# A two-layer graph kernel on one core: scatter matrices made in the iteration that multiplies them, and one pipeline stage less

## The chip, the core and the metric

The kernel runs on one core of a Trainium2 chip. The metric is device time in microseconds (us) of one execution; lower is better. The core's engines are TensorE (PE in the profile, with PEld for its weight loads), VectorE (DVE), ScalarE (ACT), GpSimd (POOL) and SyncE (SP). Each runs its own list of instructions in order and waits on semaphores for the others. SyncE and ScalarE issue plain DMA transfers, GpSimd issues gathers by index lists (indirect DMA); all transfers run on the same 16 DMA engines.

## The reference

Inputs: `x` and `item` (10000 x 128), a sparse adjacency matrix `adj` stored densely (10000 x 10000 f32, 400 MB, about 0.02% of it and the diagonal nonzero, values 0.05 to 1), three 128 x 128 weights and two biases.

```python
def layer0(user, item, adj, W_item, b_item, W_user, b_user):
    return relu(adj @ (item @ W_item.T + b_item) + user @ W_user.T + b_user)
def layer1(H, A, W):
    s = sum(A, axis=1) ** -0.5
    return relu((s[:, None] * A * s[None, :]) @ H @ W)
x1  = layernorm(x + layer0(x, item, adj, ...))
out = layernorm(x1 + layer1(x1, adj, W1))
```

## The kernel before

The 10000 rows are 79 tiles of 128 rows (the last has 16). `adj` is read once. SyncE loads each tile in four pieces of 128 x 2500 f32 into a ring of seven (`load`, line 484 on); a piece may be overwritten when ScalarE has taken its signs and, for the piece with the tile's diagonal, when VectorE has read the diagonal (`own_diagonal`). The loads stand in one queue, so a piece that waits holds up those behind it.

The stream's loop has one iteration per tile on each engine, plus `STAGES` more to drain it (`ITERS = NT + STAGES`). In iteration i, tile i is loaded and folded, and older tiles go through later steps. What the steps do, in the order of a tile's life:

- `sign` (ScalarE, line 946): signs of a piece, and their sum per row. `fold` (TensorE, line 710): the signs of 20 column blocks, times powers of two, are summed into one 128 x 500 mask of which columns hold an entry.
- `find` (VectorE, lines 1139 to 1168): decodes the mask into at most 16 column numbers per row; `offsets` (TensorE, 719 to 723), `row_steps` (VectorE, 1126 to 1132), `entry_fields` (TensorE, 729) and `entries` (VectorE, 1176 to 1195) turn them into lists of up to 3 x 128 entries of the tile: row, column, address. The last instruction of `entries` writes `rel` (line 1195), the addresses' base.
- `gather_items` (GpSimd, 636 to 648): two small additions (`vix`, `tile_base`), three gathers of 128 single values of `adj` into `vraw`, and three gathers of 128 item rows into `G`. Rings of three.
- `scatter` (VectorE, 1202 and 1207): masks the values into `vall`, and from rows and values makes three 128 x 128 scatter matrices `M`. `aggregate` (TensorE, 738): `M` times `G`, summed over the three lists.
- `add_diagonal` (VectorE, 1217), `transpose_agg` and `transpose_x` (TensorE, 757 and 749), `project` (TensorE, 764 to 766), `residual` (VectorE, 1222 to 1226), a square root on ScalarE (1015), `norm` (VectorE, 1231 and 1232): layer 0's row tile `x1` and the scale of the second layer. `transpose_x1`, `multiply_W1` (TensorE, 774 and 781), `scale_y` and `store_y` (ScalarE, 960 and 955): the tile's `y`, scaled x1 times W1, goes to device memory.

The second layer needs `y` rows of all columns. Entries are sorted by column into five bands, and a unit of work is one band of two tiles (or the widest band of one tile): GpSimd gathers its 128 `y` rows (`gather_y`, line 612), VectorE makes its scatter matrix (`scatter2`, 1258), TensorE multiplies (`product`, 797), VectorE adds the result (`add_sums`, 1266 and 1270). Of 239 units, 183 are early: a planner (line 121 on) puts up to five in each iteration i, once the tiles whose `y` they need, and their own lists, are old enough (`LAST_TILE[b] <= i - 8`). Their gathers stand in `gather_early(i)`, in GpSimd's list ahead of `gather_items(i - 2)` (from i = 78 on behind it), their `scatter2` in VectorE's iteration i + 1, their sums in i + 2. The other 56 follow when the stream is over, in rounds (line 851 on for TensorE, 1401 on for VectorE), with the second norm and the stores of the result.

The order on each engine is written out by hand, tile by iteration. On VectorE, iteration i is:

```python
own_diagonal(i - 1); row_steps(i - 2); norm(i - 6)
add_sums(i - 2); scatter2(...) of early[i - 1]
find(i - 1); entries(i - 2); scatter(i - 3)
add_diagonal(i - 4); residual(i - 5); merge(...)
```

and on TensorE, with the four folds between: entry_fields(i - 2), transpose_agg(i - 5), transpose_x(i - 4), transpose_x1(i - 6), project(i - 5), aggregate(i - 4), multiply_W1(i - 6), the early products of i - 1, offsets(i - 1). `merge` collects the lists of up to eight tiles for the pair units.

Of the kernel before, what the change touches and what calls it, by code (L numbers as in the profile page):

```python
# [39 lines left out]
def gnn_kernel(nc, x, adj, item, W_item, b_item, W_user, b_user, W1, out):  # L40
# [9 lines left out]
    NT = -(-N // P)  # L50
# [22 lines left out]

    NF = 1 + NBD + 2 * SLOTS
    NFH = 1 + NBD + SLOTS
    STAGES = 9
    ITERS = NT + STAGES

    def half(b, t):
# [6 lines left out]
    merges, lo = [], 0  # L86
# [7 lines left out]
    def tiles_of(unit):  # L94
        b, n = unit
        return [n] if b == WIDE else [t for t in (2 * n, 2 * n + 1) if t < NT]
# [24 lines left out]
    units = [(WIDE, t) for t in range(NT)] + [(b, k) for b in range(WIDE) for k in range(NP)]  # L121
    early, early_sums, order = [], [], []
    for i in range(ITERS - 2):
        ready = [u for u in units if u not in order and u[0] > 0 and LAST_TILE[u[0]] <= i - 8
                 and merges[merge_of[tiles_of(u)[-1]]][1] - 1 <= i - 8]
        mates = collections.Counter(tiles_of(u)[0] // 2 for u in ready)
        ready.sort(key=lambda u: (-mates[tiles_of(u)[0] // 2], tiles_of(u)[0] // 2, WIDE - u[0], u[1]))
        now = []
        for u in ready:
            tiles_now = sorted({t for v in now + [u] for t in tiles_of(v)})  # L130
            if len(now) < EARLY and len(tiles_now) <= 2 * LSLOTS and apart(tiles_now, now + [u]):
                now.append(u)
        tiles_now = sorted({t for u in now for t in tiles_of(u)})
        now = number(tiles_now, now)
        early.append([len(order) + n for n in range(len(now))])
        order += now
        early_sums.append([(t, in_turn(t, early[i])) for t in tiles_now])
# [54 lines left out]
    with ExitStack() as ctx:  # L192
# [265 lines left out]
        def live(t):  # L458
            return 0 <= t < NT
# [234 lines left out]
        def _(pe):  # L694
# [7 lines left out]
            def fold(t, p):  # L702
                n = height(t)
                pe.wait_ge(s_sign[p], t + 1)
                if p == 0:
                    pe.wait_ge(s_mread, max(t - 1, 0))
                src = signs[(PIECES * t + p) % SIGN_RING]
                for j in range(BPP):
                    blk = p * BPP + j
                    last = nc.tensor.matmul(psM[t % 2][:, 0:CW], pow2[0:n, blk, :], src[0:n, j * CW:(j + 1) * CW],  # L710
                                            start=(blk == 0), stop=(blk == NB - 1))
                last.then_inc(s_fold[p], 1)
# [29 lines left out]
            def transpose_x(t):  # L742
                if t % XT == 0 or t == 0:
                    pe.wait_ge(s_x[t // XT % 2], landed(t // XT))
                pe.wait_ge(s_xTc, t)
                pe.wait_ge(s_aggc, t)
                pe.wait_ge(s_x1c, max(t - 2, 0))
                pe.wait_ge(s_y, max(t - 2, 0))
                nc.tensor.transpose(psX, xall[:, t, :], ident[:, :]).then_inc(s_xt, 1)

            def transpose_agg(t):
                pe.wait_ge(s_aggv, t + 1)
                pe.wait_ge(s_aggc, t)
                pe.wait_ge(s_xTc, t + 1)
                pe.wait_ge(s_x1c, max(t - 1, 0))
                pe.wait_ge(s_y, max(t - 1, 0))
                nc.tensor.transpose(psT, agg[t % 2][:, 0:D], ident[:, :])
                nc.tensor.matmul(psR, agg[t % 2][:, D:C], ident[:, :], start=True, stop=True).then_inc(s_aggT, 1)
# [56 lines left out]
            for i in range(ITERS):  # L815
                if live(i):
                    fold(i, 0)
                if live(i - 2):
                    entry_fields(i - 2)
                if live(i - 5):  # L820
                    transpose_agg(i - 5)
                if live(i):
                    fold(i, 1)
                if live(i - 4):
                    transpose_x(i - 4)
                if live(i - 6):
                    transpose_x1(i - 6)
                if live(i - 5):
                    project(i - 5)
                if live(i):  # L830
                    fold(i, 2)
                if live(i - 4):
                    aggregate(i - 4)
                if live(i - 6):
                    multiply_W1(i - 6)
                if live(i):
                    fold(i, 3)
                if i >= 1:
                    sum_chunks(i - 1)
                if live(i - 1):  # L840
                    offsets(i - 1)
                if i == NT + 3:
                    pe.wait_ge(s_idx, NT)
                    nc.tensor.matmul(bank[2][:, 0:NT * NS], ones_m[:, :], cs_all[:, :, :].rearrange("p t s -> p (t s)"),
                                     start=True, stop=True).then_inc(s_tot, 1)
# [92 lines left out]
        def _(act):  # L938
# [18 lines left out]
            def scale_y(t):  # L957
                act.wait_ge(s_W1, t + 1)
                act.wait_ge(s_x1, t + 1)
                nc.scalar.activation(zacc[:, t, :], psW, ACT.Copy, scale=scales[:, t, 0:1]).then_inc(s_y, 1)  # L960
# [18 lines left out]
            for i in range(ITERS):  # L979
                if live(i):  # L980
                    sign(i, 0)
                if i == 0:
                    for j, (dst, ps_w) in enumerate(((WiT, bank[3][:, 0:P]), (WuT, bank[5][:, 0:P]))):
                        act.wait_ge(s_wT, j + 1)
                        nc.scalar.copy(dst[:, :], ps_w).then_inc(s_wTc, 1)
                if live(i - 7):
                    scale_y(i - 7)
                    store_y(i - 7)
                    scale_x1(i - 7)
                if live(i - 2):  # L990
                    own_rows(i - 2)
                if live(i):
                    sign(i, 1)
                if live(i - 5):
                    copy_agg(i - 5)
                if live(i):
                    sign(i, 2)
                if live(i - 4) or live(i - 6):
                    act.wait_ge(s_xt, min(i - 3, NT))
                    act.wait_ge(s_x1t, max(i - 5, 0))  # L1000
                if live(i - 4):
                    t = i - 4
                    act.wait_ge(s_z, max(t - 1, 0))
                    nc.scalar.copy(xT[t % 2][:, :], psX).then_inc(s_xTc, 1)
                if live(i - 6):
                    t = i - 6
                    act.wait_ge(s_W1, t)
                    nc.scalar.copy(x1T[:, :], psX1).then_inc(s_x1c, 1)
                if live(i):
                    sign(i, 3)  # L1010
                if live(i - 5):
                    t = i - 5
                    act.wait_ge(s_var, t + 1)
                    act.wait_ge(s_x1, max(t - 1, 0))
                    nc.scalar.activation(sq[t % 2][:, :], agg[t % 2][:, D:D + 3:2], ACT.Sqrt).then_inc(s_std, 1)  # L1015
# [47 lines left out]
        def _(dve):  # L1063
# [250 lines left out]
            for i in range(ITERS):  # L1314
                if live(i - 1):
                    own_diagonal(i - 1)
                if live(i - 2):
                    row_steps(i - 2)
                if live(i - 6):
                    norm(i - 6)  # L1320
                if i >= 2 and early[i - 2]:
                    add_sums(i - 2)
                for c in early[i - 1] if i >= 1 else []:
                    dve.wait_ge(s_L2, max(c - (MRING - 1), 0))
                    scatter2(c, M2[c % MRING][:, :], s_M2)
                if live(i - 1):
                    find(i - 1)
                if live(i - 2):
                    entries(i - 2)
                if live(i - 3):  # L1330
                    scatter(i - 3)
                if live(i - 4):
                    add_diagonal(i - 4)
                if live(i - 5):
                    residual(i - 5)
                if live(i - 3) and i - 2 == merges[merge_of[i - 3]][1]:
                    merge(merge_of[i - 3])
                if NT <= i < NT + ZPARTS:

                    dve.wait_ge(s_sign[PIECES - 1], NT)  # L1340
                    dve.wait_ge(s_diag, NT)
                    z0, z1 = [len(others) * P * n // ZPARTS for n in (i - NT, i - NT + 1)]
                    nc.vector.memset(late_rows[:, z0:z1], 0.0).then_inc(s_zlate, 1)
                if i > NT:
                    room = [c for c in range(ahead, len(order)) if ready_at(c) <= i][:AHEAD]
                    build_ahead(ahead + len(room))
# [160 lines left out]
```

## Time and profile before

| | us |
|---|---|
| median of 3 runs (1313.78 to 1315.1) | 1314.94 |
| the profiled execution | 1312.53 |
| its span, from first to last instruction | 1310.9 |
| VectorE busy | 1035.4 (79%) |
| TensorE busy (matmul) | 904.3 (69%) |
| ScalarE busy | 891.5 (68%) |
| GpSimd busy | 742.8 (57%) |

The mean granted TensorE clock is 0.790 of full speed. Read the table as averages over two parts: the stream of the adjacency matrix, up to some 1100 us, in which 443 MB pass the DMA engines nearly all, and a part without loads behind it. An engine's share of the span says little on either part alone.

### The profile page before, as it was taken

How to read it: one execution, taken by the hardware profiler on the slowest of the kernel's cores; microseconds unless marked ns; L12 is line 12 of the kernel's file. 1: busy time of each engine (PE TensorE's matmuls, PEld its weight loads, DVE VectorE, ACT ScalarE, POOL GpSimd, SP SyncE). 2: the span in 40 equal slices, each digit the busy share in tenths (PEclk: the TensorE clock that was granted, in tenths of full speed). 3: DMA queues.
4: the chain of work that ended last, by engine and by line, in shares of the span. 5: the costliest groups of instructions: out<-in, count | busy, mean ns of one | idle time of the engine just before them, and what ended most of it. 6: DMA issues, size and time to landing. Idle time of an engine off the chain costs nothing. (4 is left out here: it accounts for less than half of the span.)

```text
span 1310.9 us, 20968 instructions
## 1 busy us (share of the span) xinstructions
PE 904.3 (69%) x4587; PEld 528.9 (40%) x4587; DVE 1035.4 (79%) x5383; ACT 891.5 (68%) x1288; POOL 742.8 (57%) x912
## 2 busy tenths in 40 slices
PE   3667766677766666767667767767876787858653
PEld 1234444333333333444434434434444444435442
DVE  3587787887877777888888888988899798764796
ACT  5777787877877777667887678777777777411144
POOL 1335435445354445775566757576675677566774
PEclk9688788877778898787988889887889888565555
DMA  9999999999999999999999999999999997101143
GB/s 381 405 409 408 366 400 405 391 403 409 408 386 402 395 392 391 357 367 398 403 403 388 401 379 388 397 402 405 376 397 395 394 369 225 27 20 34 41 112 88
DMA packets 111476, 443.03 MB, mean 338 GB/s; under 512 B 23664, under 2 KB 64164, under 8 KB 71348
## 3 DMA queue, kind: packets, MB, share of 16 engines
q1 hardware_dynamic: 66004, 410.46, 78.5%
q0 software_dynamic: 22816, 20.92, 5.6%
q10 hardware_dynamic: 22528, 10.25, 2.8%
q8 instruction: 43, 0.70, 0.2%
q14 instruction: 85, 0.70, 0.1%
HBM read 441.75 MB, written 10.24 MB: 345 GB/s over the span
## 5 line engine op out<-in xcount | busy, mean ns | idle before, releaser
L946 ACT ACTIVATE signs<-arena 128x2500 bf16<-128x2500 f32 (+1 forms) x316 | 721.2, 2283 | 67.9 <-DMA arena<-in_adj_dram 55.8
L710 PE MATMUL bank<-signs,pow 128*128 128x500 bf16 (+1 forms) x1580 | 490.1, 451 | 318.5 <-ACT signs L946 316.3
L710 PEld LDWEIGHTS bank<-signs,pow 128*128 128x128 bf16 (+1 forms) x1580 | 155.4, 111 | 530.7 <-ACT signs L946 373.2
L646 POOL DMA_INDIRECT G<-in_L_gnn_item_feat_dram,jall x237 | 237.5, 1002 | 72.2 <-issue 71.9
L642 POOL DMA_INDIRECT vraw<-in_adj_dram,vix x237 | 228.0, 962 | 68.7 <-issue 64.5
L636 POOL TENSOR_TENSOR vix<-rel,tile_base 128x3 uint32<-128x3 uint32 x79 | 15.3, 194 | 290.7 <-DVE vall L1202 252.8
L612 POOL DMA_INDIRECT Gy<-y_scratch,jpair x145 | 146.2, 1008 | 47.3 <-issue 41.4
L1015 ACT ACTIVATE sq<-agg 128x2 f32<-128x2 f32 x79 | 16.0, 202 | 193.0 <-DVE agg L1226 192.7
L612 POOL DMA_INDIRECT Gy<-y_scratch,jall x78 | 78.1, 1002 | 61.1 <-PE bank L797 31.8
L797 PE MATMUL bank<-Gy,My 64*128 64x128 f32 (+1 forms) x576 | 82.8, 333 | 17.4 <-DMA Gy<-y_scratch,jpair 11.5
L738 PEld LDWEIGHTS bank<-G,M 128*128 128x128 f32 x474 | 83.4, 238 | 17.5 <-issue 7.9
L797 PEld LDWEIGHTS bank<-Gy,My 64*128 64x128 f32 (+1 forms) x576 | 64.0, 218 | 43.1 <-issue 31.1
L1217 DVE SCALAR_TENSOR_TENSOR agg<-own,diag,bank 128x129 f32<-128x129 f32 x79 | 27.5, 348 | 68.0 <-PE bank L738 67.9
L738 PE MATMUL bank<-G,M 128*128 128x129 f32 x474 | 80.8, 316 | 0.0
L1207 DVE TENSOR_SCALAR M<-iota_e,rall,vall 128x128 f32<-128x128 f32 x237 | 69.5, 354 | 3.7 <-DVE vall L1202 0.6
L1126 DVE CAST fields<-bank 128x21 bf16<-128x21 f32 x79 | 13.9, 176 | 66.0 <-PE bank L723 64.4
L1139 DVE TENSOR_REDUCE low_all<-bank 128x1 f32<-128x500 f32 x79 | 52.8, 669 | 13.3 <-PE bank L710 13.3
L946 ACT ACTIVATION_READ_ACCUMULATOR signs<-arena 128x1 f32 (+1 forms) x316 | 59.0, 187 | 0.0
L966 ACT ACTIVATE arena<-arena,sq 128x128 f32<-128x128 f32 x79 | 31.7, 402 | 38.5 <-ACT arena L960 38.5
L1024 ACT ACTIVATE arena<-arena 128x128 f32<-128x128 f32 x79 | 32.5, 482 | 34.8 <-DVE arena L1393 34.8
L765 PE MATMUL bank<-WuT,xT 128*128 128x128 f32 x158 | 50.2, 410 | 0.0
L764 PE MATMUL bank<-bias,rs 2*128 2x128 f32 x158 | 46.9, 384 | 0.0
(179 smaller groups left out, 1824.1 us busy)
## 6 DMA issues: line engine op xcount, KB each, us to landing
arena<-in_adj_dram SPq DMA_DIRECT2D x312, 1250.0 KB, 16.3
own<-in_L_gnn_item_feat_dram ACTq DMA_DIRECT2D x78, 64.0 KB
y_scratch<-arena ACTq DMA_DIRECT2D x78, 64.0 KB, 8.1
arena<-in_x_dram SPq DMA_DIRECT2D x9, 512.0 KB, 16.2
out_dram<-arena SPq DMA_DIRECT2D x18, 256.0 KB, 2.4
vraw<-in_adj_dram,vix POOLq DMA_INDIRECT x237
G<-in_L_gnn_item_feat_dram,jall POOLq DMA_INDIRECT x237
Gy<-y_scratch,jpair POOLq DMA_INDIRECT x145, 4.7
```

The costliest lines, as they stand in the source:

```text
L612: pool.indirect_dma_start(into, None, y_dram[0:known, :], bass.IndirectOffsetOnAxis(ap=index, axis=0), bounds_check=known - 1, oob_is_err= ...
L642: pool.indirect_dma_start(vraw[r][:, q:q + 1], None, adj_flat, bass.IndirectOffsetOnAxis(ap=vix[r][:, q:q + 1], axis=0)).then_inc(s_vg[r], 16)
L646: pool.indirect_dma_start(G[r][:, q, 0:D], None, item, bass.IndirectOffsetOnAxis(ap=jall[:, t * CH + q:t * CH + q + 1], axis=0), bounds_ch ...
L710: last = nc.tensor.matmul(psM[t % 2][:, 0:CW], pow2[0:n, blk, :], src[0:n, j * CW:(j + 1) * CW], start=(blk == 0), stop=(blk == NB - 1))
L738: last = nc.tensor.matmul(psG, M[t % 2][:, q, :], G[r][:, q, :], start=(q == 0), stop=(q == CH - 1))
L764: nc.tensor.matmul(psZ, rs2[:, :], bias2[:, 0:D], start=True, stop=False)
L765: nc.tensor.matmul(psZ, xT[t % 2][:, :], WuT[:, :], start=False, stop=False)
L797: return nc.tensor.matmul(into, tables[h, :], gathered[h, :], start=first, stop=last)
L946: nc.scalar.activation(signs[k % SIGN_RING][0:n, :], piece[k % ADJ_RING][0:n, :], ACT.Sign, accum_out=sgn_all[0:n, t, p:p + 1]).then_inc(s ...
L1024: nc.scalar.activation(zacc[:, t, :], xall[:, t, :], ACT.Identity, bias=nmr2[:, t:t + 1], scale=rstd2[:, t:t + 1]).then_inc(s_o, 1)
L1139: nc.vector.tensor_reduce(low_all[:, t:t + 1], m, AX_X, ALU.min)
L1207: last = nc.vector.tensor_scalar(M[t % 2][:, q, :], iota_e[:, :], rall[:, c:c + 1], vall[:, c:c + 1], ALU.is_equal, ALU.mult)
```

## The change

Every step from `scatter` to `store_y` comes one iteration sooner. On VectorE, `scatter(i - 3)` keeps its index and moves ahead of add_sums, scatter2, find and entries, behind `norm`; on TensorE, `aggregate` multiplies tile i - 3 in place of i - 4, so in the iteration in which VectorE makes the matrices. `add_diagonal`, `residual`, `norm`, the transposes, `project`, `multiply_W1`, `scale_y`, `store_y` and `scale_x1` each take a tile that is one younger, at their old places. The planner lets early units start one iteration sooner, and the loop has one iteration less.

```diff
-    STAGES = 9
+    STAGES = 8
...
-        ready = [u for u in units if u not in order and u[0] > 0 and LAST_TILE[u[0]] <= i - 8
-                 and merges[merge_of[tiles_of(u)[-1]]][1] - 1 <= i - 8]
+        ready = [u for u in units if u not in order and u[0] > 0 and LAST_TILE[u[0]] <= i - 7
+                 and merges[merge_of[tiles_of(u)[-1]]][1] - 1 <= i - 7]
...
-                if live(i - 5):
-                    transpose_agg(i - 5)
+                if live(i - 4):
+                    transpose_agg(i - 4)
...
-                if live(i - 4):
-                    aggregate(i - 4)
-                if live(i - 6):
-                    multiply_W1(i - 6)
+                if live(i - 3):
+                    aggregate(i - 3)
+                if live(i - 5):
+                    multiply_W1(i - 5)
...
-                if live(i - 7):
-                    scale_y(i - 7)
-                    store_y(i - 7)
-                    scale_x1(i - 7)
+                if live(i - 6):
+                    scale_y(i - 6)
+                    store_y(i - 6)
+                    scale_x1(i - 6)
...
-                if live(i - 6):
-                    norm(i - 6)
+                if live(i - 5):
+                    norm(i - 5)
+                if live(i - 3):
+                    scatter(i - 3)
                 if i >= 2 and early[i - 2]:
                     add_sums(i - 2)
...
                 if live(i - 3):
-                    scatter(i - 3)
+                    add_diagonal(i - 3)
                 if live(i - 4):
-                    add_diagonal(i - 4)
-                if live(i - 5):
-                    residual(i - 5)
+                    residual(i - 4)
```

## Rows read from the trace of the kernel before

**Rows 1.** Busy time by stretch: engines, clock, DMA share, GB/s; two stretches of the stream.

```profile
84.00:486.00 402.00, 283.84 (x1393) 158.34 (x1392) 310.93 (x1670) 315.46 (x435) 181.51 (x232) 0.82 1.00 397
486.00:1085.00 599.00, 435.19 (x2354) 255.35 (x2353) 512.27 (x2663) 442.69 (x617) 390.45 (x462) 0.85 0.99 389
```

**Rows 2.** Line 1195: duration min/median/max in ns, first and last start in us.

```profile
L1195 DVE SCALAR_TENSOR_TENSOR rel<-bank,col x78: 146/149/160, 43.8 to 1150.9; 128x3 uint32<-128x3 f32 x78
L1195 DVE SCALAR_TENSOR_TENSOR rel<-code,col x1: 161/161/161, 1160.0 to 1160.0; 128x3 uint32<-128x3 f32 x1
```

**Rows 3.** Timeline of VectorE, 305 to 322 us: start, us, instruction, idle before.

```profile
305.59 0.15 DVE L1195 SCALAR_TENSOR_TENSOR rel<-bank,col 128x3 uint32<-128x3 f32 x1
305.65 0.16 DVE L1202 TENSOR_TENSOR vall<-vraw,valid 128x3 f32<-128x3 f32 x1
305.85 0.86 DVE L1207 TENSOR_SCALAR M<-iota_e,rall,vall 128x128 f32<-128x128 f32 x3
...
307.24 0.35 DVE L1217 SCALAR_TENSOR_TENSOR agg<-own,diag,bank 128x129 f32<-128x129 f32 x1 [0.53 <-PE bank L738]
...
308.44 0.28 DVE L1114 SCALAR_TENSOR_TENSOR junk_d<-arena,ident 128x128 bf16<-128x128 f32 x1
...
309.86 0.18 DVE L1126 CAST fields<-bank 128x21 bf16<-128x21 f32 x1 [1.13 <-PE bank L723]
...
311.21 0.67 DVE L1139 TENSOR_REDUCE low_all<-bank 128x1 f32<-128x500 f32 x1
...
318.69 0.15 DVE L1195 SCALAR_TENSOR_TENSOR rel<-bank,col 128x3 uint32<-128x3 f32 x1
```

**Rows 4.** Timeline of GpSimd, the same iteration.

```profile
305.89 0.18 POOL L636 TENSOR_TENSOR vix<-rel,tile_base 128x3 uint32<-128x3 uint32 x1 [5.69 <-DVE vall L1202]
...
309.19 0.94 POOL L642 DMA_INDIRECT vraw<-in_adj_dram,vix  x1 [0.30 <-issue]
...
313.05 1.00 POOL L646 DMA_INDIRECT G<-in_L_gnn_item_feat_dram,jall  x1 [0.30 <-issue]
```

**Rows 5.** Gathers into Gy, 490 to 1060 us (the stream runs): start to landing.

```profile
DMA to landing us min/median/max: 5.3/6.3/7.2
```

**Rows 6.** Gathers into Gy, 1190 to 1311 us (no loads): start to landing.

```profile
DMA to landing us min/median/max: 2.5/2.5/3.0
```

**Rows 7.** Timelines of GpSimd and VectorE around 546 us.

```profile
542.14 0.95 POOL L642 DMA_INDIRECT vraw<-in_adj_dram,vix  x1 [0.30 <-issue]
...
550.63 0.16 DVE L1202 TENSOR_TENSOR vall<-vraw,valid 128x3 f32<-128x3 f32 x1 [3.29 <-DMA vraw<-in_adj_dram,vix]
```

**Rows 8.** Waits, whole span: us in total, times, longest us.

```profile
DVE vall L1202 <- DMA vraw<-in_adj_dram,vix: 8.2, 7, 3.3
```

**Rows 9.** Waits of SyncE's queue, whole span.

```profile
SPq L494 <- DVE junk_d L1114: 622.7, 72, 14.7
```

**Rows 10.** Groups of VectorE by line, 500 to 1160 us: busy us, mean ns.

```profile
L1270 DVE TENSOR_TENSOR arena<-arena,bank 128x128 f32<-128x128 f32 x131 | 27.5, 277 | 0.0
L1258 DVE TENSOR_SCALAR My<-iota_e,rpair,vpair 128x128 f32<-128x128 f32 x87 | 26.2, 365 | 0.0
L1258 DVE TENSOR_SCALAR My<-iota_e,rall,vall 128x128 f32<-128x128 f32 x66 | 20.3, 358 | 0.0
L1266 DVE SCALAR_TENSOR_TENSOR arena<-arena,diag,bank 128x128 f32<-128x128 f32 x64 | 18.1, 340 | 0.0
```

**Rows 11.** Timeline of GpSimd behind the stream.

```profile
1166.28 0.20 POOL L636 TENSOR_TENSOR vix<-rel,tile_base 128x3 uint32<-128x3 uint32 x1
...
1174.61 1.00 POOL L612 DMA_INDIRECT Gy<-y_scratch,jall  x1 [0.30 <-issue]
1175.91 1.00 POOL L612 DMA_INDIRECT Gy<-y_scratch,jpair  x1 [0.30 <-issue]
...
1294.11 0.99 POOL L612 DMA_INDIRECT Gy<-y_scratch,jpair  x1 [0.30 <-issue]
```

**Rows 12.** Waits, 1160 to 1311 us.

```profile
POOL Gy L612 <- PE bank L797: 7.6, 5, 3.8
```

More of the change, by code:

```diff
@@ L819, in _ @@
                     entry_fields(i - 2)
-                if live(i - 5):
-                    transpose_agg(i - 5)
+                if live(i - 4):
+                    transpose_agg(i - 4)
                 if live(i):
                     fold(i, 1)
+                if live(i - 3):
+                    transpose_x(i - 3)
+                if live(i - 5):
+                    transpose_x1(i - 5)
                 if live(i - 4):
-                    transpose_x(i - 4)
-                if live(i - 6):
-                    transpose_x1(i - 6)
-                if live(i - 5):
-                    project(i - 5)
+                    project(i - 4)
                 if live(i):
                     fold(i, 2)
-                if live(i - 4):
-                    aggregate(i - 4)
-                if live(i - 6):
-                    multiply_W1(i - 6)
+                if live(i - 3):
+                    aggregate(i - 3)
+                if live(i - 5):
+                    multiply_W1(i - 5)
                 if live(i):
@@ L993, in _ @@
                     sign(i, 1)
-                if live(i - 5):
-                    copy_agg(i - 5)
+                if live(i - 4):
+                    copy_agg(i - 4)
                 if live(i):
                     sign(i, 2)
[L998 to L1002, printed above, removed]
+                if live(i - 3) or live(i - 5):
+                    act.wait_ge(s_xt, min(i - 2, NT))
+                    act.wait_ge(s_x1t, max(i - 4, 0))
+                if live(i - 3):
+                    t = i - 3
                     act.wait_ge(s_z, max(t - 1, 0))
                     nc.scalar.copy(xT[t % 2][:, :], psX).then_inc(s_xTc, 1)
-                if live(i - 6):
-                    t = i - 6
+                if live(i - 5):
+                    t = i - 5
                     act.wait_ge(s_W1, t)
@@ L1010, in _ @@
                     sign(i, 3)
-                if live(i - 5):
-                    t = i - 5
+                if live(i - 4):
+                    t = i - 4
                     act.wait_ge(s_var, t + 1)
@@ L1318, in _ @@
                     row_steps(i - 2)
-                if live(i - 6):
-                    norm(i - 6)
+                if live(i - 5):
+                    norm(i - 5)
+                if live(i - 3):
+                    scatter(i - 3)
                 if i >= 2 and early[i - 2]:
@@ L1330, in _ @@
                 if live(i - 3):
-                    scatter(i - 3)
+                    add_diagonal(i - 3)
                 if live(i - 4):
-                    add_diagonal(i - 4)
-                if live(i - 5):
-                    residual(i - 5)
+                    residual(i - 4)
                 if live(i - 3) and i - 2 == merges[merge_of[i - 3]][1]:
```

## The prediction

> **What bounds the kernel now.** I read first the table of stretches, then the waits, then one iteration on each engine's timeline. In the table of stretches [rows 1] the reader is to see that the DMA share is 1.00 and 0.99 while the adjacency streams, at 397 and 389 GB/s, and that no engine comes near to that (VectorE 310.93 of 402.00 us, ScalarE 315.46). So the stream is bound by the DMA engines, and VectorE has slack. Its pace: the last instruction of entries (line 1195, below "rel") starts first at 43.8 and last, for tile 78, at 1160.0 [rows 2], so 78 intervals take 1116.2 us, 14.31 us each. What comes behind it, from the end of the last rel at 1160.14 to the span's end at 1310.9, is a tail of 150.8 us. The profiled execution took 1312.53 us, 1.6 more than its span and 2.4 less than the median of 1314.94. My sum is made against 1312.53.
>
> **The iteration on VectorE.** In the timeline of a light iteration [rows 3] rel ends at 305.74, and scatter's first instruction (line 1202) follows at 305.65 without a wait; rel of the next tile ends at 318.84. Scatter there belongs to a tile whose values were asked for a whole interval earlier. That is what the change takes away: scatter(i-3) moves from behind entries(i-2) to ahead of find(i-1), so the values of tile i-3, whose indices rel of the iteration before has only just written, are wanted at the start of the next iteration. Behind the waiting instruction on VectorE stand add_sums, scatter2, find and entries, and entries writes the next indices. So a loop closes that did not exist before: rel, GpSimd's three value gathers, their landing, scatter, (early work), find, entries, next rel. Its length is the new interval, if it is over 14.31.
>
> **The loop's terms.**
> 1. rel to the last value gather. GpSimd starts vix at 305.89 and the third gather at 309.19 [rows 4], 3.45 us after rel's end.
> 2. Its landing. No row shows when a value gather lands. Nearest are GpSimd's row gathers from y, of the same 128 rows from the same queue: start to landing 5.3/6.3/7.2 us (min, median, max) while the stream runs [rows 5], 2.5 us in the tail, where it doesn't [rows 6]. One direct sight in the heavy part agrees with the loaded ones: the third value gather starts at 542.14, and VectorE, waiting for it, goes on at 550.63 [rows 7], 8.5 us. So values land 5.95 us after rel on idle DMA engines, and 8.75 to 10.65 on loaded ones. Today VectorE waited for them 7 times, 8.2 us in all [rows 8], because an interval of 14.31 covers them.
> 3. Scatter to the next rel. Scatter from 305.65 to 306.71, 1.06; low_all (find's first) at 311.21 to rel's end at 318.84, 7.63 [rows 3]; 0.05 between: 8.74.
> The sum of a light iteration is 5.95 + 8.74 = 14.7 us with idle DMA engines, 8.75 + 8.74 = 17.5 with the shortest loaded landing, 18.5 with the median one.
>
> Which landing? The loop slows the loads: a tile's four pieces are 5.12 MB, 12.9 us at 397 GB/s, so at an interval of 18 the engines carry loads for some 70% of it. When? SyncE waits most for own_diagonal (line 1114) [rows 9], which frees the piece with the diagonal and whatever stands behind it in the ring. After the change own_diagonal comes behind add_diagonal and residual, about 1.5 us after rel (307.24 to 308.72 in the timeline [rows 3]). So loads start again just ahead of the third gather at 3.45, and it meets them. I take the shortest loaded landing, 5.3: loaded, but never as densely as today. Weighting by the loads' share gives nearly the same (2.5 + 0.70 x 3.8 = 5.2).
>
> The Trainium skill's page "DMA: Bandwidth & Descriptors", section "Queues, rings and completion order", says that a DMA engine takes turns among queues and empties a whole packet of some 9 to 17 descriptors before it turns to the next one. By that rule one load in flight is enough for the full delay, and the sum would be that of the median loaded landing, 1706 us (below), instead of 1632; the trace agrees so far as 6.3 against 2.5 us goes.
>
> 4. Early work in the loop. add_sums and scatter2 now stand between scatter and find. They are 26.2 + 20.3 + 27.5 + 18.1 = 92.1 us in the stretch from 500 to 1160 [rows 10], 1.18 us an interval on the mean over 78. They cost nothing extra today, as the DMA engines set the pace.
>
> **What is hidden.** add_diagonal, residual, own_diagonal, row_steps and norm (307.24 to 311.21, 1.13 of it a wait for TensorE [rows 3]) run while VectorE would wait for values, at 4 us against 8.75. Thus the wait before scatter should be some 5 to 6 us an iteration. The aggregation of tile i-3, now in the iteration of its scatter, needs the item rows too: the third row gather starts at 313.05 [rows 4], 7.3 us after rel, and lands 6.3 later, at 13.6; add_diagonal needs it at the next rel, 17.5. That leaves 4 us, so this costs nothing, but at an interval below 14 it would. ScalarE and TensorE have the same work in a longer iteration. The planner gives the same 183 early products, each one iteration sooner.
>
> **The tail.** GpSimd sets its pace: gathers start at 1174.61 and 1175.91, 1.30 apart, up to the last at 1294.11 [rows 11], with 7.6 us of waits for TensorE [rows 12]. One iteration less takes five early gathers from behind the last items, 5 x 1.30 = 6.5. And vix of tile 78 started at 1166.28, 6.1 after its rel, as five early gathers were in front of it [rows 11]; with an interval of 18 to 20 against 14.8 of issuing (the third row gather ends at 8.3 after rel, five early ones take 6.5) GpSimd is done by then: 6.0 more. Tail 150.8 - 12.5 = 138.
>
> **The sum.** First rel 44, then 75 intervals of 8.75 + 8.74 + 1.18 = 18.67 (1400), the last three with no loads left, 5.95 + 8.74 + 1.18 = 15.87 (48), tail 138, outside the span 1.6: 1632 us. Bounds: idle landing throughout, 44 + 78 x 15.87 + 138 + 1.6 = 1421; median loaded landing, 75 x 19.67 in its place, 1706; the longest, 75 x 20.57, 1774.
>
> **Rivals.**
> *The gathers land quickly*, as the stream no longer fills the engines: 1421 if always, up to 1560 if mostly. For it: 2.5 us in the tail [rows 6], and a stream that pauses each interval. Against it: loads restart at 1.5 us in each interval. The skill's same page, section "Anatomy of one DMA", has a fixed cost of about 2.0 us for a GpSimd transfer, nothing more for so few bytes; by it the interval would be 3.45 + 2.0 + 8.74 + 1.18 = 15.4 and the time 1383. The row of the tail nearly agrees, the one of the stream doesn't.
> *The loop is longer than its terms*: landings as loaded as today, and in iterations with five early gathers the last two, which wait for TensorE's products, put off vix by up to 2.6 us. 1700 to 1820.
> *The other side, the wait is covered*: the stream stays bound by DMA and only the tail shrinks, 1312.5 - 12.5 = 1300. It decides from an interval of 14.47 (44 + 78 x 14.47 + 139.6 = 1312), so from a landing 1.1 us after the third gather's start; the shortest seen is 2.5. For it speaks VectorE's slack alone.
>
> **How the numbers follow.** The forecast, 1560 to 1700, has 0.62; quick landing (1420 to 1560) 0.16; the longer loop (1700 to 1820) 0.14; the covered wait 0.06; 0.02 between that and 1420. Half of each neighbour gives the range 1470 to 1740, with 0.78. A measurement of this kernel tells 0.2%, 2.6 us, from no change: faster 0.05, same 0.02, slower 0.93.
>
> **What would show it.** In the profile after: VectorE's wait before line 1202 for the value gather, about 78 times and 5 us each, in place of 7 times; the interval of line 1195 from 17.5 us (light) to 20; the DMA share of the stream near 0.75; early work that shows in the interval; GpSimd idle for rel; a tail near 138. An interval near 14.3 with a full DMA share would prove it wrong, and a landing below 5 us in the stream would put it too high.

## The result, and the profile after

The changed kernel takes 1807.8 us (median of 4 runs, 1806.68 to 1810.3) against 1315.02 us for the kernel before (4 runs, 1313.78 to 1317.0): 1.3748 times as long, 95% interval 1.3724 to 1.3772. That is slower, as forecast, but 176 us beyond the forecast of 1632 and 68 beyond the range's upper end.

The page's head and its DMA line, the row of scatter's first instruction (busy us, mean ns of one, and what ended the idle time before it) and the stretches of the stream (columns as in [rows 1]):

```profile
span 1806.4 us, 20968 instructions
...
DMA  9976677777676676667766666668667666631123
...
L1202 DVE TENSOR_TENSOR vall<-vraw,valid 128x3 f32<-128x3 f32 x79 | 13.0, 165 | 634.6 <-DMA vraw<-in_adj_dram,vix 634.6
```

```profile
100.00:600.00 500.00, 282.61 (x1187) 142.81 (x1187) 261.27 (x1404) 267.39 (x375) 156.52 (x200) 0.71 0.70 272
600.00:1600.00 1000.00, 572.10 (x2634) 306.79 (x2635) 571.57 (x2986) 493.17 (x690) 431.60 (x512) 0.72 0.68 260
1600.00:1806.00 206.00, 125.90 (x567) 84.84 (x565) 153.14 (x714) 64.69 (x162) 128.73 (x135) 0.54 0.20 53
```

The DMA engines, full before [rows 1], are busy for 0.70 and 0.68 of the stream. VectorE waits for values at every one of 79 tiles, 634.6 us in all, where it waited 7 times for 8.2 us [rows 8]. TensorE's granted clock is 0.71 and 0.72 in place of 0.82 and 0.85, so less often at the higher of its two levels; it also does the same work in a longer time. The iteration below holds no wait of VectorE for TensorE, so this is no cause of the new length.

Line 1195 (rel), whole and in two stretches, with the answers to [rows 2]:

```profile
L1195 DVE SCALAR_TENSOR_TENSOR rel<-bank,col x78: 145/151/152, 43.7 to 1656.7; 128x3 uint32<-128x3 f32 x78
L1195 DVE SCALAR_TENSOR_TENSOR rel<-code,col x1: 164/164/164, 1667.6 to 1667.6; 128x3 uint32<-128x3 f32 x1
...
L1195 DVE SCALAR_TENSOR_TENSOR rel<-bank,col x31: 149/151/152, 99.9 to 710.5; 128x3 uint32<-128x3 f32 x31
...
L1195 DVE SCALAR_TENSOR_TENSOR rel<-bank,col x41: 145/151/151, 710.5 to 1580.8; 128x3 uint32<-128x3 f32 x41
```

The first rel comes when it did, the last 507.6 us later. 30 light iterations (no early work yet but in the last of them) last 610.6 us, 20.35 each; 40 heavy ones 870.3 us, 21.76 each. The whole loss lies in these intervals, and the tail is shorter. One light iteration, on VectorE, GpSimd and SyncE's queue together (start, us, instruction, idle before):

```profile
403.46 0.15 DVE L1195 SCALAR_TENSOR_TENSOR rel<-bank,col 128x3 uint32<-128x3 f32 x1
403.76 0.18 POOL L636 TENSOR_TENSOR vix<-rel,tile_base 128x3 uint32<-128x3 uint32 x1 [12.48 <-DVE rel L1195]
404.52 0.98 POOL L642 DMA_INDIRECT vraw<-in_adj_dram,vix  x1 [0.31 <-issue]
404.83 0.28 DVE L1114 SCALAR_TENSOR_TENSOR junk_d<-arena,ident 128x128 bf16<-128x128 f32 x1
405.19 2.58 SPq L495 DMA_DIRECT2D arena<-in_adj_dram  x4
405.80 0.95 POOL L642 DMA_INDIRECT vraw<-in_adj_dram,vix  x1 [0.30 <-issue]
407.06 0.94 POOL L642 DMA_INDIRECT vraw<-in_adj_dram,vix  x1 [0.31 <-issue]
415.17 0.16 DVE L1202 TENSOR_TENSOR vall<-vraw,valid 128x3 f32<-128x3 f32 x1 [8.71 <-DMA vraw<-in_adj_dram,vix]
...
423.65 0.15 DVE L1195 SCALAR_TENSOR_TENSOR rel<-bank,col 128x3 uint32<-128x3 f32 x1
```

Read it as one closed loop. Rel ends at 403.61; the third value gather starts at 407.06, 3.45 later; its values are there at 415.17, 8.11 after that; scatter, find and entries end at 423.80, another 8.63: 20.19. GpSimd idles 12.48 us for rel. Between, own_diagonal (line 1114) frees the ring, and at 405.19, 1.6 us after rel's end, SyncE issues four loads in 2.58 us, a whole tile. By their starts (405.19, 405.56, 406.05 and 407.44) two of them stand ahead of the second value gather and three ahead of the third.

The waits that changed (us in total, times, longest); behind own_diagonal SyncE's queue now waits 1145.4 us against 622.7 [rows 9], since VectorE comes to it later:

```profile
POOL vix L636 <- DVE rel L1195: 727.4, 75, 37.3
...
SPq L494 <- DVE junk_d L1114: 1145.4, 73, 20.9
```

The early work of VectorE from 700 to 1670 us (answers to [rows 10]), 93.6 us, and GpSimd's last value list:

```profile
L1270 DVE TENSOR_TENSOR arena<-arena,bank 128x128 f32<-128x128 f32 x131 | 27.5, 280 | 0.0
L1258 DVE TENSOR_SCALAR My<-iota_e,rpair,vpair 128x128 f32<-128x128 f32 x90 | 26.7, 355 | 0.0
L1258 DVE TENSOR_SCALAR My<-iota_e,rall,vall 128x128 f32<-128x128 f32 x68 | 20.7, 346 | 0.0
L1266 DVE SCALAR_TENSOR_TENSOR arena<-arena,diag,bank 128x128 f32<-128x128 f32 x66 | 18.7, 343 | 0.0
```

```profile
1671.69 0.20 POOL L636 TENSOR_TENSOR vix<-rel,tile_base 128x3 uint32<-128x3 uint32 x1
```

### The profile page after: what moved, and what is told of

It is laid out like the page before. It is cut to its first block and busy times, and to the rows that moved or that the text cites. A ratio compares the mean times of both kernels' runs of the same rounds, so it can differ in the third digit from the quotient of the medians.

```text
span 1806.4 us, 20968 instructions
## 1 busy us (share of the span) xinstructions
PE 1032.6 (57%) x4587; PEld 556.8 (31%) x4587; DVE 1033.3 (57%) x5383; ACT 885.7 (49%) x1288; POOL 741.6 (41%) x912
## 5 line engine op out<-in xcount | busy, mean ns | idle before, releaser
L710 PE MATMUL bank<-signs,pow 128*128 128x500 bf16 (+1 forms) x1580 | 566.9, 508 | 287.2 <-ACT signs L946 284.8
L1202 DVE TENSOR_TENSOR vall<-vraw,valid 128x3 f32<-128x3 f32 x79 | 13.0, 165 | 634.6 <-DMA vraw<-in_adj_dram,vix 634.6
L710 PEld LDWEIGHTS bank<-signs,pow 128*128 128x128 bf16 (+1 forms) x1580 | 174.5, 121 | 540.0 <-ACT signs L946 340.7
L738 PE MATMUL bank<-G,M 128*128 128x129 f32 x474 | 99.3, 363 | 184.9 <-issue 184.7
L719 PE MATMUL bank<-cs_all,before 128*128 128x5 bf16 x79 | 13.2, 167 | 216.6 <-DVE rel L1195 216.6
L797 PE MATMUL bank<-Gy,My 64*128 64x128 f32 (+1 forms) x576 | 88.0, 347 | 19.5 <-DMA Gy<-y_scratch,jpair 13.9
L719 PEld LDWEIGHTS bank<-cs_all,before 128*128 128x128 bf16 x79 | 7.9, 101 | 250.3 <-issue 250.2
L797 PEld LDWEIGHTS bank<-Gy,My 64*128 64x128 f32 (+1 forms) x576 | 69.5, 232 | 49.1 <-issue 38.0
L758 PE MATMUL bank<-ident,agg 128*1 128x128 f32 x158 | 45.7, 391 | 0.0
```

The lines of the kernel that those rows point to most:

```text
L738: last = nc.tensor.matmul(psG, M[t % 2][:, q, :], G[r][:, q, :], start=(q == 0), stop=(q == CH - 1))
L797: return nc.tensor.matmul(into, tables[h, :], gathered[h, :], start=first, stop=last)
```

## The experiments

The theory (A): the loop sets the interval, and its landing is long because the three gathers meet the loads that own_diagonal lets go all at once just ahead of the second and third. The rival (B): any load in flight costs the gathers the same 8 us, whenever it started. A second question was whether the order on VectorE alone does it, or the shift of the stages too; a third, whether the wait can be hidden by putting scatter elsewhere.

In the table, intervals are from the starts of line 1195, light over 30 iterations and heavy over 41, and "landing" is the time from the start of a tile's third value gather to its completion event in the trace. Where only one execution was made, the time stands alone, beside a median of the kernel before of 1314 to 1317 us that was measured with it.

| kernel | us | interval light / heavy | landing light / heavy | tail |
|---|---|---|---|---|
| before | 1315 | 13.83 / 14.66 | 5.95 / 6.44 | 150.8 |
| after | 1807.8 | 20.36 / 21.76 | 8.19 / 7.80 | 138.7 |
| e3 scatter moved alone | 1812.36 | 20.27 / 21.69 | 8.16 / 7.80 | 147.7 |
| e1 own_diagonal late | 1570.66 | 17.16 / 18.39 | 4.79 / 3.80 | 139.4 |
| e2 own_diagonal early | 1761.38 | 20.06 / 20.82 | 7.70 / 6.68 | 138.8 |
| e7 one load in flight | 1936.05 | 22.42 / 22.58 | 4.74 / 3.86 | 138.7 |
| e10 two loads in flight | 1787.75 | 19.89 / 21.55 | 7.71 / 7.60 | 138.8 |
| e8 one value gather | 1387.03 | 14.20 / 16.47 | 4.57 / 4.54 | 135.9 |
| e4 scatter behind find | 1428.67 | 14.04 / 17.50 | 6.26 / 7.18 | 138.8 |
| e5 and aggregate late | 1478.95 | 16.24 / 17.08 | 3.50 / 5.41 | 144.5 |
| e5b and ten buffers | 1479.71 | 16.14 / 17.09 | 3.68 / 3.65 | 144.2 |
| e6 = e4, ten buffers | 1357.93 | 14.05 / 15.90 | | 137.2 |
| e9 = before, ten buffers | 1313.95 | 14.05 / 14.55 | 6.37 / 6.33 | 149.0 |

**e3: scatter moved alone.** The kernel before, with nothing but scatter's new place; all stages as before.

```diff
                 if live(i - 6):
                     norm(i - 6)
+                if live(i - 3):
+                    scatter(i - 3)
...
                     entries(i - 2)
-                if live(i - 3):
-                    scatter(i - 3)
```

> The kernel before with scatter alone moved to its early place; aggregate and all behind it stay one iteration later, nine drain stages. Both theories: the loop from rel through the value gathers to the next rel is there without the rest of the change, interval 20 to 21, time 1810 to 1830 (the changed kernel plus the 12 us of its shorter tail). If the steps that moved by one iteration cost something themselves (a rival), the time is clearly below 1790.

Measured: 1812.36 us, and the same wait:

```profile
DVE vall L1202 <- DMA vraw<-in_adj_dram,vix: 633.6, 79, 9.8
```

Both theories expected that. The order on VectorE alone makes the loop: 20.76 us an interval on the mean over 78, against 20.82 after. Of the shift of the stages only a shorter tail shows, 147.7 - 138.7 = 9 us, of which some 5 are left in the time.

**e1: own_diagonal late.** After, with own_diagonal behind scatter, so that loads start when the values are there.

```diff
-                if live(i - 1):
-                    own_diagonal(i - 1)
...
                 if live(i - 3):
                     scatter(i - 3)
+                if live(i - 1):
+                    own_diagonal(i - 1)
```

> The changed kernel with own_diagonal moved behind scatter, so that the loads it releases start only when the values have landed. Theory A (the second and third value gather queue behind the burst of loads that own_diagonal releases 1.5 us after rel): values land 2.5 to 4 us after the third gather starts, in place of 8.1; interval of rel 15 to 16.5 us, time 1400 to 1530. Theory B (a landing of 8 us is what any load in flight costs, wherever the loads start): 8 us still, interval about 20, time 1790 to 1810.

Measured: 1570.66 us, 237 less than after. The wait, one stretch and one iteration:

```profile
DVE vall L1202 <- DMA vraw<-in_adj_dram,vix: 350.6, 79, 8.5
```

```profile
100.00:500.00 400.00, 256.07 (x1129) 130.33 (x1127) 250.74 (x1341) 254.78 (x354) 148.36 (x189) 0.72 0.83 322
```

```profile
408.64 0.94 POOL L642 DMA_INDIRECT vraw<-in_adj_dram,vix  x1 [0.30 <-issue]
412.71 0.16 DVE L1202 TENSOR_TENSOR vall<-vraw,valid 128x3 f32<-128x3 f32 x1 [4.86 <-DMA vraw<-in_adj_dram,vix]
413.69 0.28 DVE L1114 SCALAR_TENSOR_TENSOR junk_d<-arena,ident 128x128 bf16<-128x128 f32 x1
414.06 1.96 SPq L495 DMA_DIRECT2D arena<-in_adj_dram  x4
```

The four loads now start behind the gathers, and the third lands after 4.07 us here in place of 8.11, though the DMA engines carry more (share 0.83 against 0.70). So the load on the engines as a whole isn't what costs 8 us: B falls in its plain form, and when loads start matters. A had expected more of it, a landing of 2.5 to 4 us and 1400 to 1530 us in all; 4.79 in light iterations and 1570.66 miss that.

**e2: own_diagonal early.** After, with own_diagonal(i) between find and entries, some 2 us ahead of rel, so that the burst starts before the gathers and not between them.

```diff
-                if live(i - 1):
-                    own_diagonal(i - 1)
...
                     find(i - 1)
+                if live(i):
+                    own_diagonal(i)
```

> The changed kernel with own_diagonal of the tile just loaded put ahead of entries, one iteration sooner, so that the burst starts some 2 us ahead of rel and part of it is through when the third gather starts. Theory A: the first gather now waits too, but the third meets less of the burst: landing 5 to 6.5 us after its start, interval 17.5 to 19, time 1620 to 1720. Theory B: 8 us, time 1790 to 1810.

Measured: 1761.38 us, landing 7.70 and 6.68, above what the theory expected. The time misses its 1620 to 1720 too. Two us of lead are not enough for the burst to fade: by an estimate from [rows 1], a tile's 5.12 MB at 397 GB/s keep the engines for some 13 us. The theory missed here: loads that started ahead of the gathers cost nearly as much as loads that start between them.

**e7 and e10: one load, two loads.** After, with SyncE waiting before each load until the one before it (e10: the one before that) has landed. Line numbers are two higher.

```diff
+                    if k > 0:
+                        sp.wait_ge(s_adj[(k - 1) % ADJ_RING], 16 * ((k - 1) // ADJ_RING + 1))
                     sp.dma_start(piece[k % ADJ_RING][0:n, :], ...)
```

> The changed kernel, but SyncE starts a piece's load only when the one before has landed, so that never more than one load is ahead of a gather. Theory A (the gathers queue behind the loads that start together): the third value gather lands 4 to 5.5 us after its start in place of 8.1, rel to rel in the loop 16 to 17.7, but the loads alone now take 4 x 5 = 20 us a tile, so the time is 1700 to 1860. Theory B (any load costs the same): landing 8 us, and time 1800 or more.

> The changed kernel, but SyncE starts a piece's load only when the last but one has landed, so that at most two loads are ahead of a gather. Theory A: the third value gather lands between the one-load figure of e7 and the changed kernel's 8.1, 5.5 to 7.2 us after its start; interval of rel 3.5 + that + 8.74, 17.7 to 19.4 in the light part; time 1600 to 1730. Theory B: 8 us, 1790 or more.

Measured for e7: 1936.05 us. The loads one by one set the pace there (SyncE waits 1589.8 us for them), so its time, above A's 1700 to 1860 and within B's 1800 or more, says nothing on the loop, but its landings do: 4.74 and 3.86 for values, and the gathers into Gy between 490 and 1060 us, which took 5.3/6.3/7.2 before [rows 5] and 2.4/6.4/7.5 after, take:

```profile
DMA to landing us min/median/max: 2.4/4.5/5.8
```

For e10: 1787.75 us, landing 7.71 and 7.60, one iteration of it:

```profile
404.37 0.95 POOL L644 DMA_INDIRECT vraw<-in_adj_dram,vix  x1 [0.30 <-issue]
410.99 0.16 DVE L1204 TENSOR_TENSOR vall<-vraw,valid 128x3 f32<-128x3 f32 x1 [7.22 <-DMA vraw<-in_adj_dram,vix]
```

One load in flight costs the third gather some 2 us over none (2.5 us, last section), two cost nearly what four cost. For two loads A had expected a landing of 5.5 to 7.2 us and 1600 to 1730 us in all, and both were missed; the numbers come near to B's 8 us and 1790. So B fails for one load and for loads behind the gathers, and A fails in how the delay grows.

**e8: one value gather.** After, with only the last of the three value gathers issued, right behind vix. The kernel leaves out the values of the other two lists: they take a constant that is set at the start, so its output is not the reference's. Line numbers are one higher.

```diff
-                for q in range(CH):
+                for q in range(CH - 1, CH):
...
-                dve.wait_ge(s_vg[r], 16 * CH * (t // RING + 1))
+                dve.wait_ge(s_vg[r], 16 * (t // RING + 1))
```

> The changed kernel with only the last of the three value gathers issued (the other two lists take a constant, so these entries' weights are left out). It starts 0.9 us after rel, ahead of the burst. Loop theory: 0.9 + 2.5 to 4 + 8.74, 12.1 to 13.7 us, shorter than the interval the loads set: light intervals 13.8 to 14.5, DMA share near 1.0 again, time 1290 to 1340, tail near 138. If steps that the change moved cost something beyond this loop (rival), the interval stays above 16 and the time above 1400.

Measured: 1387.03 us. One iteration and its stretch:

```profile
402.62 0.15 DVE L1196 SCALAR_TENSOR_TENSOR rel<-bank,col 128x3 uint32<-128x3 f32 x1
403.69 0.98 POOL L643 DMA_INDIRECT vraw<-in_adj_dram,vix  x1 [0.31 <-issue]
408.00 0.16 DVE L1203 TENSOR_TENSOR vall<-vraw,valid 128x3 f32<-128x3 f32 x1 [2.36 <-DMA vraw<-in_adj_dram,vix]
```

```profile
100.00:450.00 350.00, 249.97 (x1193) 138.23 (x1193) 264.98 (x1419) 264.93 (x370) 108.31 (x150) 0.79 0.98 390
```

The law of the loop holds on other numbers: start 0.91 after rel, landing 4.57, then 8.74, gives 14.22; measured 14.20 in light iterations, as expected. In heavy ones the three terms are 1.42, 4.54 and 10.44, early work among them, 16.40 in all, and 16.47 was measured; these make the time longer than the 1290 to 1340 expected.

The lone gather lands in 4.57 us though the stream is nearly full again (0.98). That doesn't show what other gathers of its tile ahead of it would cost, as it also starts ahead of the loads. The completion events of the other traces, taken in their order, tell more. In the light part of after, the three gathers of a tile land 3.5, 6.9 and 8.2 us after their starts, so the first, which like the lone one starts ahead of the loads, is quick with two behind it. Before, they land after 5.7, 5.6 and 6.0 (the 27 of 30 light iterations whose events are complete): being the third costs 0.3 us there.

**e4: scatter behind find.** After, with scatter between find and entries: some 5.5 us of find cover the landing.

```diff
-                if live(i - 3):
-                    scatter(i - 3)
...
                     find(i - 1)
+                if live(i - 3):
+                    scatter(i - 3)
```

> The changed kernel with scatter put between find and entries: still one iteration sooner than before, but 5.5 us of find and all early work now run while the values land. Loop theory: rel to landing 9 to 11.5, scatter 1.06, entries 2.1, 12.2 to 14.6 us, no longer than the interval that the loads set; interval near 14.3, tail near 138, time 1295 to 1310 against 1315 before. Rival (the wait goes elsewhere): the item rows land 13 to 14.5 us after rel and add_diagonal waits for the aggregation behind them: interval 15 to 15.8, time 1350 to 1420.

Measured: 1428.67 us (1418.84 to 1434.88), 1.0844 times before (1.0786 to 1.0902). That is slower than the theory (1295 to 1310) and the rival (1350 to 1420) expected. Two stretches, and some of the waits:

```profile
100.00:450.00 350.00, 241.31 (x1210) 134.49 (x1211) 269.57 (x1440) 272.41 (x377) 157.22 (x201) 0.86 1.00 396
450.00:1150.00 700.00, 470.81 (x2357) 274.34 (x2356) 512.25 (x2653) 444.26 (x622) 383.38 (x455) 0.80 0.87 337
```

```profile
POOL Gy L612 <- PE bank L797: 102.5, 22, 8.2
...
PEld bank L738 <- DVE M L1207: 51.2, 14, 5.9
DVE vall L1202 <- DMA vraw<-in_adj_dram,vix: 46.0, 25, 4.1
```

In the light part the stream is bound by the DMA engines again (share 1.00, 14.04 an interval), so the wait is hidden. In the heavy part it isn't (0.87, 17.50), for reasons that are no longer the landing alone: aggregate on TensorE, ahead of the last fold, waits for the matrices; and the last early gathers wait for a free buffer among eight (`GRING`), with vix queued behind them on GpSimd. VectorE itself now waits longer for TensorE than for values: 114.2 us for the results of `offsets` (line 1126) and 97.8 for the aggregation (line 1217), against 64.4 and 67.9 before.

**e5, e5b and e6: which of these two.** e5 is e4 with aggregate behind the last fold and sum_chunks on TensorE; e6 is e4 with ten buffers; e5b has both.

```diff
-GRING = 8
+GRING = 10
...
-                if live(i - 3):
-                    aggregate(i - 3)
...
                     sum_chunks(i - 1)
+                if live(i - 3):
+                    aggregate(i - 3)
```

> e4 (scatter between find and entries) with aggregate moved on TensorE behind the fourth fold and the early products, ahead of offsets. Theory: in e4 it was aggregate, waiting for scatter's matrices ahead of the fourth fold, that held up fold, early products and offsets, and so row_steps; with that gone TensorE's other work no longer stands behind the value gathers. Light intervals stay near 14.2, heavy ones fall from 16 to 21 to about 15; time 1300 to 1325. Rival (the last early gathers of an iteration, which wait for TensorE's products, put off vix and with it the values): heavy intervals stay above 16, time above 1380.

> e5 with ten buffers in place of eight for gathered y rows, so that the fourth and fifth early gather of an iteration need not wait for products of the iteration before. Theory of e5: within 5 us of e5. Rival: clearly faster than e5, by 30 us or more.

> e4 (scatter between find and entries) with ten buffers in place of eight for gathered y rows. If e4's heavy intervals come from aggregate, which waits for scatter's matrices ahead of TensorE's fourth fold (theory), they stay near 17 us and the time stays at 1400 to 1435; if they come from the last early gathers that put off vix (rival), they fall to about 15 and the time to 1320 to 1370.

Measured: e5 1478.95 us (ratio 1.1239, 1.1195 to 1.1282), e5b 1479.71 (1.1232, 1.1174 to 1.129), e6 1357.93 (1.0302, 1.0275 to 1.0329). e5 was expected at 1300 to 1325; it is slower than e4 even in the light part, 16.24 against 14.04, because the wait moved:

```profile
DVE agg L1217 <- PE bank L738: 320.9, 79, 13.4
```

add_diagonal now waits for aggregate, which stands behind the folds, which wait for ScalarE's signs; and ScalarE's square root waits for residual, behind add_diagonal. Another loop, through TensorE and ScalarE, closes at some 16 us, and there ten buffers do nothing (e5b); its path is read from the waits, and no run takes it apart. e6 falls out the other way than I had held likelier: the buffers are worth 71 us, the heavy interval falls from 17.50 to 15.90, and the wait of the early gathers from 102.5 us to 2.7:

```profile
POOL Gy L612 <- PE bank L797: 2.7, 9, 0.3
...
PEld bank L738 <- DVE M L1207: 84.6, 26, 6.0
```

What is left over, 1.2 us a heavy iteration over before, goes with aggregate's wait for the matrices; that this wait alone makes it was not shown.

**e9: the kernel before with ten buffers.** The same one-line edit on before.

```diff
-GRING = 8
+GRING = 10
```

> The kernel before with ten buffers in place of eight for gathered y rows and nothing else. Theory: the loads set its pace and it waits for values 8 us in all, so 1310 to 1318, no difference that can be told. Rival: late vix costs the heavy part something that is hidden in its intervals of 14.7 against 13.8 in the light part: 1285 to 1308.

Measured: 1313.95 us (12 runs) against 1316.45 (17 runs), ratio 0.9976 (0.9959 to 0.9994): 0.24% less, a margin close to what can be measured, and no difference that counts, as the theory expected. In it VectorE doesn't wait for values at all. The buffers help where GpSimd's queue stands between rel and the value gathers, and before, where an interval covers the landing, that is worth almost nothing.

## Why the prediction was right in direction and short in size

Over all 78 intervals, from the end of rel and the starts of the third value gather and of vall in the trace:

| mean us per interval | predicted | measured |
|---|---|---|
| rel to the third value gather | 3.45 | 3.51 |
| its landing, until scatter starts | 5.19 (75 of 5.3, 3 of 2.5) | 7.67 |
| scatter to the next rel, with early work | 9.92 | 9.64 |
| interval | 18.56 | 20.82 |

78 x (20.82 - 18.56) = 176 us, the whole miss: +5, +193 and -22 from the three lines. First rel (43.9), tail (138.7) and the 1.6 us outside the span are as predicted within 1 us.

- *The mechanism* held: VectorE's move closes a loop through GpSimd and the DMA engines, which takes the place of the DMA engines as the bound. e3 shows that the move alone does it, e8 that the sum of the terms, with its own start and landing, gives the interval within 0.02 us in light iterations and 0.07 in heavy ones.
- *The step that failed is the landing* (term 2 and "Which landing?"): "I take the shortest loaded landing, 5.3: loaded, but never as densely as today." It was 8.2 us in light and 7.8 in heavy iterations, longer than the 7.2 that was the longest bound. For the kernel before, the rows were good: its own third gathers landed after 5.95 and 6.44 us (table), near the median of 6.3 in [rows 5], and the 8.5 of [rows 7] is at the upper end of its stream (5.0 to 8.5). What failed is the step from there to the new order, by the mean share of the engines: a share of 0.70 was to make the landing shorter, and it grew. e1 has the larger share (0.83) and the shorter landing (4.79), as loads start behind the gathers; e7, with one load in flight, has the same share of 0.70 (100 to 800 us) and lands after 4.74. The prediction saw that "loads start again just ahead of the third gather" and did not price it. That the loads' order around the gathers decides between 5 and 8 us is shown; why it makes 8 in the new order, and 6 in the fuller stream of before, stays open.
- *The rule that one load is enough for the full delay*, drawn in the prediction from the Trainium skill's page "DMA: Bandwidth & Descriptors", section "Queues, rings and completion order" (an engine takes turns among queues, a packet at a time), would have given 1706, the closer number. The runs don't bear that reading out: one load in flight gives 4.7 us, two give 7.7, four let go together 8.2. The 1706 came closer only since it took a longer landing, which is luck.
- *Early work*: 1.18 us an interval was expected to show in full. Scatter to rel takes 8.66 in light iterations and 10.41 in heavy ones, 9.64 over all, so 78 x (9.64 - 8.66) = 76 us show, of 93.6 busy.
- *What is hidden* held: add_diagonal follows rel at once in the iteration from 1194 us on, without a wait for the item rows' aggregation. The wait before scatter is 634.6 / 79 = 8.0 us and not 5 to 6, by the same 2.5 us that the landing was short.
- *The tail* is right as a sum (138.7 for 138), but not in its parts: vix of tile 78 started 4.0 us after its rel [6.1 before, rows 11], where it was expected at once. So 2.1 us came from there and not 6.0, and 10.0 from elsewhere, the five gathers' 6.5 perhaps among them; no run takes that apart.
- *The DMA share*, 0.75 expected, is 0.70 and 0.68, by the longer interval.
- *The rivals*: the longer loop (1700 to 1820) has the right time, but by half of its reason; vix was not put off (the third gather starts 3.53 us after rel in heavy iterations), and landings were longer than those of the stream before, not equal. The quick landing never came while loads ran. The covered wait did not come either; e4 and e6 show what it takes to get near it.

## What to carry to other kernels

When a step that consumes is moved ahead of the step that asks for the next data, write down the loop that closes, from request to request, and hold its length against the bound of today: every term of it but one was here to be read within 0.3 us from the trace of before. A landing that was read in one order of the transfers is not that of another: look at how many transfers are in flight or start around the request in the new order, not at the mean load, and where no row shows that, let the range reach to the longest landing seen (here 8.5 us in [rows 7], where the bound was 7.2). If the step must move, put it as late as its consumer allows: behind find it cost 8%, and 3% once GpSimd had buffers enough, against 37% ahead of it.

## What the runs showed of the hardware

- The third of three gathers of 128 single values landed after 2.5 us with no loads left (tiles 75 to 77 in after), 4.7 us with one load of 1.28 MB in flight at a time (light part of e7), 7.7 with two (light part of e10) and 8.2 where own_diagonal let four go together, mostly three or four of them ahead of it (light part of after).
- A stream that fills the engines without a pause cost less than that: with a DMA share of 1.00 the third landed after 6.0 us (light part of before) and 6.3 (light part of e4), against 8.2 at 0.70. Why is open. Before, a tile's loads start close together too, but later: the first of them 4.4 us after rel in the median light iteration, and so mostly behind the third gather, where it is 1.6 after. That is not the whole of it: in the 6 light iterations of before in which two or three loads start between the first gather and the third, it landed after 6.5 us on the mean, and in e2, where none do, after 7.7.
- A gather alone, started ahead of the loads, landed after 4.57 us at a share of 0.98 (e8); the first of three, started ahead of them too, after 3.5 (after).
